# Down projection in native fp32 and its halves spread over the scan's slots by a table

## The chip, the cores and the metric

One core of a Trainium2 chip runs the whole program. The metric is the time of one execution on the device in microseconds (us). Runs of the kernel before took 1835.03 us in the median of three (1833.19 to 1837.23).

## What is computed

Four layers, one behind the other, each with a residual, on x of 4 batches of 512 rows by 512:

```
x = x + quantized_product(layernorm(x), fside, ctx)    # attention-like, int8 emulated
x = x + ffn(layernorm(x))                              # weights are lut[idx], 16 entries, inner width 1376
x = x + scan(ctx, z=layernorm(x))                      # state-space scan: 512 channels, 16 states, 512 steps
x = x + experts(layernorm(x))                          # 32 experts, top 8 of them per row
# the ffn:  h = silu(x @ lut[gate_idx].T) * (x @ lut[up_idx].T);  y = h @ lut[down_idx].T
# the scan: state = state * exp(dt * A) + dt * u * B;  y = sum over states of state * C
```

The change bears on `h @ lut[down_idx].T`, on the store of its weights and on the order of the ffn's work beside the scan.

## The kernel before

PE is TensorE, DVE VectorE, ACT ScalarE, POOL GpSimd, SP the engine that here only issues DMAs. All waits are semaphores written out by hand; each engine runs its instructions in the order of the code.

**Front block** (to 510 us). The first layer is done, and beside it the ffn's weights are looked up: 176 lookup slots, in each a one-hot of indices on DVE (L765) that PE multiplies by the table (L458). Eight slots make one of 22 *weight halves*. ACT copies a finished half from PSUM to a staging tile `front_wst` with two buffers (`evict`, L605), and SP stores it to DRAM (`store_w`, L313 to L319, two DMAs a half). Table values are split into two numbers of fp32r, a reduced form of fp32 that PE multiplies in one pass: rows 0 to 63 of the staging tile are the high parts, rows 64 to 127 the low parts, and each row has gate, up and down columns (2 KB each). POOL does a few small operations for the first layer (`scale_and_shift`, `root_of_ratio` L429, `weight_scales` L433). The block ends with a barrier of all engines.

**Scan stage** (`mix_and_experts_block`, 520 to 1183 us). It has 64 *slots*, 16 for each of the four batches. In a slot DVE makes four scans (L2392) of 128 channels by 512 steps, one for each of four states, and two products with C (L2400). Each scan needs a decay `exp(dt A)` that ACT writes to PSUM (L2057); there is one buffer, so ACT writes the next one only once a scan is done. POOL makes the product `dt u B` of four states for the next slot (L1535), PE sums the products over the states (`sum_states`, L1775, 16 matmuls with an identity; L1782 adds 4 in every fourth slot). In batches 2 and 3 POOL also sends rows to the experts (L1581).

Between these runs the ffn, of 22 *halves* a batch (128 inner columns and 256 rows each):

- `up` (PE, L1749): 24 matmuls of 128x256 for gate and up, into one of two PSUM banks `G`;
- `tanh` (ACT, L2063), then `hidden` (DVE, L2374 and L2376): the half's inner values `hf`, in fp32;
- `high_half` (ACT, L2069) rounds them to fp32r, `low_half` (DVE, L2383) subtracts that from `hf`: `hhi` and `hlo`, four buffers each (`HBUF`);
- `down` (PE, L1763): for each of two tiles of 128 rows three fp32r matmuls of 128x512 (high by high, high by low, low by high), added up in PSUM in `Dp`.

SP loads the weights again for each batch (`load_up`, `load_down`). Which half is done in which slot is given by numbers: `halves_of_slot` starts in slot 3 of a batch with two `up` halves a slot, one in slots 3, 4, 6 and 15. `downs_of_slot` has a half's `down` two slots after its `up`, none in slot 5, and in slot 6 (`Z_SLOT`) those of slots 3 and 4, at the slot's end, behind transposes. The halves formed by DVE in slot g are those whose `up` is in slot g-1; DVE's first `hidden` stands behind scan 0, its second behind scan 1, the low halves behind scan 3, ahead of the second product. In slots 0, 2, 3, 6, 7 and 8 DVE has further work, the *fillers*: moments, residuals, the gate of the batch before. PE's order in a slot is: second half of the last slot's sums, downs, ups, first half of this slot's sums. At slot 15 of batches 1 and 2 PE makes transposes for the expert stage behind the ups; ACT copies them out between its decays. Behind the last slot stand the downs that are left, the last residual (`last_residual`, L2419), and then the expert stage, to 1835 us.

Of the kernel before, what the change touches and what calls it, by code (L numbers as in the profile page):

```python
# [969 lines left out]

def halves_of_slot(g):

    b, l = divmod(g, UNITS)
    if g < 0 or b >= NB or l < FIRST_SLOT:
        return []
    done = sum(1 if k in ONE_IN else 2 for k in range(FIRST_SLOT, l))
    return [HALVES * b + done + k for k in range(1 if l in ONE_IN else 2)]


def downs_of_slot(g):  # L980

    l = g % UNITS
    if l == Z_SLOT - 1:
        return []
    early = halves_of_slot(g - 3) if l == Z_SLOT else []
    return early + halves_of_slot(g - 2)


def mix_and_experts_block(nc, d, s, out, filled, w_out, x1_out, ahead_in, ahead):
# [4 lines left out]
    with ExitStack() as ctx:  # L994
# [1045 lines left out]
        def _(act):  # L2040
# [24 lines left out]
            def high_half(i):  # L2065
                act.wait_ge(h_ready, i + 1)
                if i >= HBUF:
                    act.wait_ge(half_done, i - HBUF + 1)
# [725 lines left out]
```

## Time and profile before

| | |
|---|---|
| runs | 1835.03 us in the median, 1833.19 to 1837.23 |
| profiled execution, span from first to last instruction | 1835.6 us (the page gives no other time of it) |
| busy share of the span | PE 84%, DVE 71%, ACT 50%, POOL 44% |
| mean granted clock of TensorE | 0.903 of full speed |
| front block, scan stage, expert stage | to 510, 520 to 1183, 1183 to 1835 us |

The profile is one execution on the chip as the hardware's profiler saw it. Times are in us from its first instruction. A row of the timeline gives the start, the time of one or several instructions in a row (x and their count), the engine, the line of the kernel, what it writes and reads, and, in brackets, how long the engine stood idle before it and what ended that. Ends of matmuls are modelled: matmuls overlap at their ends, so their pace is read from one start to the next. A native fp32 matmul leaves one record a pass. `SPq` is SP issuing a DMA. A row of the windows gives a stretch and its length, then for PE, PEld (weight loads), DVE, ACT and POOL the busy time and, in brackets, the count of instructions, then TensorE's granted clock, the mean busy share of the DMA engines and what they moved.

### The profile page before, as it was taken

What the parts mean: (1) busy time and instruction counts of PE and PEld (TensorE: products, weight loads), DVE (VectorE), ACT (ScalarE), POOL (GpSimd) and SP (SyncE); (2) the same over time, 40 slices, a digit from 0 to 9 for tenths busy, and PEclk for the clock granted to TensorE, in tenths of its full rate; (3) what the DMA queues carried; (4) which work ended last, traced back from release to release, by engine and by line L of the source; (5) the groups of instructions that cost most, each with busy time, mean ns of one, the idle gap of its engine ahead of it and who ended that gap; (6) DMA issues with size and microseconds to landing.
All of it is one profiled execution on the core that took longest, in us unless ns stands there. A gap on an engine that the chain in (4) does not pass through costs nothing. (4 is left out here: it accounts for less than half of the span.)

```text
span 1835.6 us, 26417 instructions
## 1 busy us (share of the span) xinstructions
PE 1548.8 (84%) x9418; PEld 1316.3 (72%) x9426; DVE 1312.4 (71%) x1901; ACT 910.1 (50%) x1577; POOL 799.1 (44%) x485
## 2 busy tenths in 40 slices
PE   5857768678638986997799689978999999999896
PEld 4444455445428986896799579847898999989785
DVE  5776588776769989998999999744555555555452
ACT  3444544536344445354444534425666666665563
POOL 1010010010055456545679557566516676762545
PEclk9877878888769997998799789979999999999998
DMA  7988789986873491376269437759989999999876
GB/s 203 345 264 261 289 312 371 322 304 200 307 261 105 173 358 63 135 266 257 65 222 387 197 112 247 268 207 335 357 291 246 255 257 261 258 247 237 214 171 85
DMA packets 189014, 445.87 MB, mean 243 GB/s; under 512 B 42688, under 2 KB 44736, under 8 KB 178640
## 3 DMA queue, kind: packets, MB, share of 16 engines
q1 hardware_dynamic: 116112, 283.76, 46.0%
q0 software_dynamic: 31760, 74.48, 17.2%
q10 hardware_dynamic: 41008, 85.89, 12.9%
q8 instruction: 78, 1.28, 0.3%
q14 instruction: 56, 0.46, 0.1%
HBM read 246.97 MB, written 205.48 MB: 246 GB/s over the span
## 5 line engine op out<-in xcount | busy, mean ns | idle before, releaser
L1535 POOL TENSOR_TENSOR mix_st<-mix_Bb,mix_du 128x2048 f32<-128x2048 f32 x64 | 293.4, 4585 | 229.1 <-DVE mix_st L2400 208.5
L2392 DVE TENSOR_TENSOR_SCAN mix_st<-mix_YY,mix_st 128x512 f32<-128x512 f32 x256 | 311.7, 1217 | 35.1 <-ACT mix_YY L2057 34.8
L2057 ACT ACTIVATE mix_YY<-mix_dt,mix_A 128x512 f32<-128x512 f32 x256 | 177.0, 691 | 283.7 <-DVE mix_st L2392 283.5
L1614 POOL DMA_INDIRECT out_x<-moe_ys,moe_meta x130 | 209.8, 1614 | 196.9 <-ACT moe_ys L2205 106.5
L1749 PE MATMUL mix_G<-mix_xThi,mix_wup 128*128 128x256 f32 x1408 | 273.6, 291 | 15.4 <-issue 14.5
L1749 PEld LDWEIGHTS mix_G<-mix_xThi,mix_wup 128*128 128x128 f32 x1408 | 232.2, 199 | 18.5 <-issue 16.9
L1956 PE MATMUL mix_Dp<-moe_xhi,moe_whi 128*128 128x288 f32 x768 | 233.0, 303 | 2.5 <-ACT moe_xhi L2168 1.5
L1956 PE MATMUL mix_Dp<-moe_xhi,moe_wlo 128*128 128x288 f32 x768 | 227.3, 296 | 0.0
L1956 PE MATMUL mix_Dp<-moe_xlo,moe_whi 128*128 128x288 f32 x768 | 227.3, 296 | 0.0
L458 PE MATMUL front_L<-front_oh,front_pick 128*128 128x512 f32 x528 | 176.3, 471 | 45.1 <-ACT front_wst L605 28.4
L1775 PE MATMUL mix_YY<-mix_ident,mix_st 128*128 128x128 f32 x1024 | 146.5, 298 | 72.5 <-DVE mix_st L2400 72.5
L1749 PE MATMUL mix_G<-mix_xTlo,mix_wup 128*128 128x256 f32 x704 | 204.2, 290 | 0.0
L2542 DVE TENSOR_TENSOR moe_xlo<-mix_G,moe_xhi 128x512 fp32r<-128x512 f32 (+1 forms) x160 | 101.9, 638 | 139.2 <-ACT moe_xhi L2168 136.3
L1775 PEld LDWEIGHTS mix_YY<-mix_ident,mix_st 128*128 128x128 f32 x1024 | 126.7, 153 | 84.4 <-DVE mix_st L2400 47.8
L765 DVE TENSOR_SCALAR front_oh<-front_idx,front_kcol 128x1536 fp32r<-128x1536 int32 x176 | 176.6, 1048 | 14.4 <-PE front_L L458 10.5
L458 PEld LDWEIGHTS front_L<-front_oh,front_pick 128*128 128x128 f32 x528 | 108.7, 218 | 94.6 <-DVE front_oh L765 40.4
L2400 DVE TENSOR_TENSOR mix_st<-mix_st,mix_Cb 128x1024 f32<-128x1024 f32 x128 | 165.8, 1295 | 0.9
L1956 PEld LDWEIGHTS mix_Dp<-moe_xhi,moe_whi 128*128 128x128 f32 x768 | 145.2, 189 | 8.5 <-issue 2.6
L1956 PEld LDWEIGHTS mix_Dp<-moe_xlo,moe_whi 128*128 128x128 f32 x768 | 145.4, 189 | 2.3
L2532 DVE TENSOR_TENSOR moe_wlo<-moe_raw,moe_whi 128x768 fp32r<-128x768 f32 (+1 forms) x96 | 100.2, 1045 | 63.7 <-ACT moe_whi L2157 63.7
L1956 PEld LDWEIGHTS mix_Dp<-moe_xhi,moe_wlo 128*128 128x128 f32 x768 | 145.1, 189 | 0.0
L1749 PEld LDWEIGHTS mix_G<-mix_xTlo,mix_wup 128*128 128x128 f32 x704 | 140.4, 199 | 1.4
(260 smaller groups left out, 3061.5 us busy)
## 6 DMA issues: line engine op xcount, KB each, us to landing
x_by_expert<-front_zeros ACTq DMA_DIRECT2D x16, 4480.0 KB, 24.5
mix_wup<-w_halves SPq DMA_DIRECT2D x44, 1024.0 KB, 5.7
moe_raw<-in_ew SPq DMA_DIRECT2D x32, 1280.0 KB, 7.9
moe_xt<-x_by_expert SPq DMA_DIRECT2D x128, 256.0 KB, 7.6
mix_wdn<-w_halves SPq DMA_DIRECT2D x44, 512.0 KB, 7.4
front_idx<-in_idx SPq DMA_DIRECT2D x44, 384.0 KB, 8.8
w_halves<-front_wst SPq DMA_DIRECT2D x44, 384.0 KB, 7.9
mix_Bb<-bc_rows SPq DMA_DIRECT2D x16, 1024.0 KB, 10.5
```

The costliest lines, as they stand in the source:

```text
L458: last = nc.tensor.matmul(L[:, n, :], pick[:, j, :, :].rearrange("p a n -> p (a n)"), oh[:, t % OH, n * S:(n + 1) * S], start=(j == 0), st ...
L765: nc.vector.tensor_scalar(oh[:, t % OH, :], idx[:, h % 2, :], kcol[:, j:j + 1], None, ALU.is_equal).then_inc(onehot_made, 1)
L1535: nc.gpsimd.tensor_tensor(st[:, g % STBUF, :, :], Bb[:, q, :, :], du[:, k % 2, :].unsqueeze(1).to_broadcast([P, NG, S]), ALU.mult).then_in ...
L1614: pool.indirect_dma_start(out=out_rows, out_offset=bass.IndirectOffsetOnAxis(ap=meta[0:rows, e % MBUF, j, 0:1].bitcast(U32), axis=0), in_= ...
L1749: last = nc.tensor.matmul(G[:, i % 2, v, :], wup[:, j % UPBUF, part, v * D + c * P:v * D + (c + 1) * P], x[:, c, cols], start=(n == 0), st ...
L1775: last = nc.tensor.matmul(Y[:, t, :], st[:, g % STBUF, n, t * P:(t + 1) * P], ident[:, :], is_transpose=True, start=(q == 0 and n == 0 and ...
L1956: last = nc.tensor.matmul(Dp[:, m % 4, 0:HALF_U], w[:, e % 2, at:at + P], x[:, e % 2, c, cols], start=(n == 0), stop=(n == len(steps) - 1))
L2057: nc.scalar.activation(dA, dt[:, k % 2, :], ACT.Exp, scale=A[:, c, m:m + 1]).then_inc(da_ready, 1)
L2392: nc.vector.tensor_tensor_scan(r, dA, r, 0.0, ALU.mult, ALU.add).then_inc(scanned, 1)
L2400: nc.vector.tensor_tensor(r, r, Cb[:, l % GROUPS, own, :], ALU.mult).then_inc(prod_ready, 1)
L2532: nc.vector.tensor_tensor(wlo[:, e % 2, part[c]], raw[:, e % 2, part[c]], whi[:, e % 2, part[c]].bitcast(F32), ALU.subtract).then_inc(wlo_ ...
L2542: nc.vector.tensor_tensor(xlo[:, e % 2, :, at], T[:, n % 2, :].rearrange("p (c t) -> p c t", c=DC)[:, :, 0:rows], xhi[:, e % 2, :, at].bit ...
```

## The change

- The down projection takes `hf` as it is, in native fp32, against one fp32 weight: two matmuls a half in place of six. `high_half`, `low_half` and their tiles are gone.
- The down weight must then be one number. SP stores the high parts of the down columns to a new tensor `w_down` (64 rows of 2 KB, the first of now three DMAs a half); POOL adds the low parts to it in DRAM by an accumulating DMA (`add_down_low`), which waits for that store to land. ACT's `evict` of half h waits for the add of half h-2, and `load_down` and the first copies of y wait for adds too. The load of down weights has half its bytes.
- `hf` has eight buffers; `hidden` of half i waits for the `down` of half i-8.
- Two tables set the slots of `up` and `down` halves:

| slot of the batch | 3 | 4 | 5 | 6 | 7 | 8 | 9 | 10 | 11 | 12 | 13 | 14 | 15 | 16 | 17 |
|---|---|---|---|---|---|---|---|---|---|---|---|---|---|---|---|
| up, before | 1 | 1 | 2 | 1 | 2 | 2 | 2 | 2 | 2 | 2 | 2 | 2 | 1 | | |
| up, changed | 2 | 2 | 2 | 1 | 2 | 1 | 2 | 2 | 1 | 2 | 2 | 2 | 1 | | |
| down, before | | | | 2 | 2 | 1 | 2 | 2 | 2 | 2 | 2 | 2 | 2 | 2 | 1 |
| down, changed | | | | 1 | 2 | 2 | 2 | 2 | 2 | 1 | 2 | 2 | 2 | 2 | 2 |

Slots 16 and 17 are the first two of the next batch; in the last batch they stand behind the scans.

```diff
             def store_w(h):
                 i, k = divmod(h, 2)
                 sp.wait_ge(evicted, 3 * h + 3)
+                sp.dma_start(s["WD"][i][k * ROWS_H:(k + 1) * ROWS_H, :],
+                             wst[0:ROWS_H, h % 2, 2, :].bitcast(F32)).then_inc(down_high_out[h % 2], 16)
                 for q in range(2):
...
+            def add_down_low(h):
+                i, k = divmod(h, 2)
+                pool.wait_ge(down_high_out[h % 2], 16 * (h // 2) + 16)
+                pool.dma_start(s["WD"][i][k * ROWS_H:(k + 1) * ROWS_H, :], wst[ROWS_H:P, h % 2, 2, :].bitcast(F32),
+                               accum_op=ALU.add).then_inc(down_out[h % 2], 16)
...
+                if t % PAIRS == 6 and 0 < t // PAIRS <= WHALVES:
+                    add_down_low(t // PAIRS - 1)
...
                     act.wait_ge(w_out[h % 2], 32 * (h // 2))
+                    act.wait_ge(down_out[h % 2], 16 * (h // 2))
...
-ONE_IN = (3, 4, 6, 15)
+UPS_IN = {3: 2, 4: 2, 5: 2, 6: 1, 7: 2, 8: 1, 9: 2, 10: 2, 11: 1, 12: 2, 13: 2, 14: 2, 15: 1}
+DOWNS_IN = {6: 1, 7: 2, 8: 2, 9: 2, 10: 2, 11: 2, 12: 1, 13: 2, 14: 2, 15: 2, 16: 2, 17: 2}
...
-HBUF = 4
+HBUF = 8
...
                 for t in range(HT):
-                    for n, (hid, part) in enumerate(((hhi, 0), (hhi, 1), (hlo, 0))):
-                        last = nc.tensor.matmul(Dp[:, half * HT + t, :], hid[0:rows, i % HBUF, t * P:(t + 1) * P],
-                                                wdn[0:rows, j % DNBUF, part, :],
-                                                start=(h // 2 == 0 and n == 0), stop=(h // 2 == CH - 1 and n == 2))
+                    last = nc.tensor.matmul(Dp[:, half * HT + t, :], hf[0:rows, i % HBUF, t * P:(t + 1) * P],
+                                            wdn[0:rows, j % DNBUF, :], start=(h // 2 == 0), stop=(h // 2 == CH - 1))
...
             def hidden(i):
                 dve.wait_ge(tanh_ready, i + 1)
+                if i >= HBUF:
+                    dve.wait_ge(half_done, i - HBUF + 1)
...
-                for i in formed:
-                    low_half(i)
```

Lines have other numbers in the changed kernel. POOL's rows at the end of the front block, before, up to the barrier and the first product of the scan stage (`front_root` and `front_dg` serve the first layer):

```order
L429 TENSOR_TENSOR front_root<-front_ratio,front_half 128x4 [waits front_ratio_ready]
L433 TENSOR_TENSOR front_dg<-front_ident,front_xsc 128x512 [waits front_wscale_ready]
L429 TENSOR_TENSOR front_root<-front_ratio,front_half 128x2 [waits front_ratio_ready]
L433 TENSOR_TENSOR front_dg<-front_ident,front_xsc 128x512 [waits front_wscale_ready]
L162 UNCONDITIONAL_BRANCH
L1519 UNCONDITIONAL_BRANCH [waits barrier_Pool_Activation_PE_DVE_SP_gather]
L1535 TENSOR_TENSOR mix_st<-mix_Bb,mix_du 128x2048 [waits ahead_in]
```

and now, the adds being L442:

```order
L432 TENSOR_TENSOR front_root<-front_ratio,front_half 128x2 [waits front_ratio_ready]
L442 DMA w_down<-front_wst 64x512 [waits front_down_high_out1]
L436 TENSOR_TENSOR front_dg<-front_ident,front_xsc 128x512 [waits front_wscale_ready]
L442 DMA w_down<-front_wst 64x512 [waits front_down_high_out0]
L442 DMA w_down<-front_wst 64x512 [waits front_down_high_out1]
L162 UNCONDITIONAL_BRANCH
L1527 UNCONDITIONAL_BRANCH [waits barrier_Pool_Activation_PE_DVE_SP_gather]
L1543 TENSOR_TENSOR mix_st<-mix_Bb,mix_du 128x2048 [waits ahead_in]
```

Two adds, of the last two halves, now stand between POOL's last work for the front and the barrier.

PE's rows in slot 7 of batch 0, before, from the second half of the last slot's sums (L1775) over two down halves (L1763) to the next up half (L1749):

```order
L1775 MATMUL mix_YY<-mix_ident,mix_st 128x128 x7
L1763 MATMUL mix_Dp<-mix_wdn,mix_hhi 128x512 [waits late_hlo_ready,late_dn_in1]
L1763 MATMUL mix_Dp<-mix_wdn,mix_hhi 128x512
L1763 MATMUL mix_Dp<-mix_wdn,mix_hlo 128x512
L1763 MATMUL mix_Dp<-mix_wdn,mix_hhi 128x512 x2
L1763 MATMUL mix_Dp<-mix_wdn,mix_hlo 128x512
L1763 MATMUL mix_Dp<-mix_wdn,mix_hhi 128x512 [waits late_hlo_ready,late_dn_in1]
L1763 MATMUL mix_Dp<-mix_wdn,mix_hhi 128x512
L1763 MATMUL mix_Dp<-mix_wdn,mix_hlo 128x512
L1763 MATMUL mix_Dp<-mix_wdn,mix_hhi 128x512 x2
L1763 MATMUL mix_Dp<-mix_wdn,mix_hlo 128x512
L1749 MATMUL mix_G<-mix_xThi,mix_wup 128x256 [waits late_h_ready,late_up_in0]
```

and now, with L1781, L1770 and L1757 in their places:

```order
L1781 MATMUL mix_YY<-mix_ident,mix_st 128x128 [waits late_prod_ready]
L1781 MATMUL mix_YY<-mix_ident,mix_st 128x128 x7
L1770 MATMUL mix_Dp<-mix_wdn,mix_hf 128x512 [waits late_h_ready,late_dn_in0]
L1770 MATMUL mix_Dp<-mix_wdn,mix_hf 128x512
L1770 MATMUL mix_Dp<-mix_wdn,mix_hf 128x512 [waits late_h_ready,late_dn_in1]
L1770 MATMUL mix_Dp<-mix_wdn,mix_hf 128x512
L1757 MATMUL mix_G<-mix_xThi,mix_wup 128x256 [waits late_h_ready,late_up_in1]
L1757 MATMUL mix_G<-mix_xTlo,mix_wup 128x256
```

The two halves are four matmuls instead of twelve, and they wait for `hidden` on DVE instead of `low_half`. Each of these matmuls is one row here, whatever number of passes it makes.

DVE's rows in slot 6 of batch 0, before, with two halves formed (L2392 scans, L2374 and L2376 `hidden`, L2383 low halves, L2400 products):

```order
L2392 SCALAR_TENSOR_TENSOR mix_st<-mix_YY,mix_st 128x512 [waits late_da_ready,late_dbu_ready]
L2374 SCALAR_TENSOR_TENSOR mix_th<-mix_th,mix_G 128x256 [waits late_tanh_ready]
L2376 SCALAR_TENSOR_TENSOR mix_hf<-mix_th,mix_G 128x256 [waits late_dve_link]
L2392 SCALAR_TENSOR_TENSOR mix_st<-mix_YY,mix_st 128x512 [waits late_da_ready]
L2374 SCALAR_TENSOR_TENSOR mix_th<-mix_th,mix_G 128x256 [waits late_tanh_ready]
L2376 SCALAR_TENSOR_TENSOR mix_hf<-mix_th,mix_G 128x256 [waits late_dve_link]
L2392 SCALAR_TENSOR_TENSOR mix_st<-mix_YY,mix_st 128x512 [waits late_da_ready]
L2400 TENSOR_TENSOR mix_st<-mix_st,mix_Cb 128x1024 [waits late_scanned,late_c_in2]
L2392 SCALAR_TENSOR_TENSOR mix_st<-mix_YY,mix_st 128x512 [waits late_da_ready]
L2383 TENSOR_TENSOR mix_hlo<-mix_hf,mix_hhi 128x256 [waits late_hhi_ready] x2
L2400 TENSOR_TENSOR mix_st<-mix_st,mix_Cb 128x1024 [waits late_scanned,late_c_in2]
L2392 SCALAR_TENSOR_TENSOR mix_st<-mix_YY,mix_st 128x512 [waits late_da_ready,late_dbu_ready]
```

and now (L2383 scans, L2372 and L2374 `hidden`, L2391 products):

```order
L2383 SCALAR_TENSOR_TENSOR mix_st<-mix_YY,mix_st 128x512 [waits late_da_ready,late_dbu_ready]
L2372 SCALAR_TENSOR_TENSOR mix_th<-mix_th,mix_G 128x256 [waits late_tanh_ready]
L2374 SCALAR_TENSOR_TENSOR mix_hf<-mix_th,mix_G 128x256 [waits late_dve_link]
L2383 SCALAR_TENSOR_TENSOR mix_st<-mix_YY,mix_st 128x512 [waits late_da_ready]
L2372 SCALAR_TENSOR_TENSOR mix_th<-mix_th,mix_G 128x256 [waits late_tanh_ready]
L2374 SCALAR_TENSOR_TENSOR mix_hf<-mix_th,mix_G 128x256 [waits late_dve_link]
L2383 SCALAR_TENSOR_TENSOR mix_st<-mix_YY,mix_st 128x512 [waits late_da_ready]
L2391 TENSOR_TENSOR mix_st<-mix_st,mix_Cb 128x1024 [waits late_scanned,late_c_in2]
L2383 SCALAR_TENSOR_TENSOR mix_st<-mix_YY,mix_st 128x512 [waits late_da_ready]
L2391 TENSOR_TENSOR mix_st<-mix_st,mix_Cb 128x1024 [waits late_scanned,late_c_in2]
L2383 SCALAR_TENSOR_TENSOR mix_st<-mix_YY,mix_st 128x512 [waits late_da_ready,late_dbu_ready]
```

What stood between the last scan of the slot and its second product is gone; all else has its place.

## Rows read from the trace of the kernel before

**Rows 1.** windows, scan stage: length, busy us (instructions), PEclk, DMA share, GB/s

```profile
520.00:1183.00 663.00, 571.85 (x4001) 533.79 (x4002) 617.11 (x834) 299.54 (x542) 392.60 (x169) 0.90 0.57 207
```

**Rows 2.** windows, slots 8, 9, 14 and 15 of batch 1

```profile
756.12:768.02 11.90, 11.90 (x98) 11.53 (x96) 11.80 (x21) 4.63 (x9) 4.60 (x1) 1.00 0.54 185
768.02:777.16 9.14, 9.14 (x67) 8.51 (x66) 9.07 (x14) 4.66 (x9) 7.32 (x5) 1.00 0.49 147
815.37:825.64 10.27, 10.27 (x79) 9.78 (x78) 9.12 (x14) 3.99 (x8) 4.62 (x1) 1.00 0.90 340
825.64:838.59 12.95, 12.95 (x102) 12.41 (x102) 9.20 (x14) 4.58 (x10) 7.08 (x2) 1.00 0.93 331
```

**Rows 3.** timeline of PE: start, us, instructions [idle before, releaser]

```profile
800.21 0.71 PE L1763 MATMUL mix_Dp<-mix_wdn,mix_hhi 128*128 128x512 f32 x2
...
803.04 0.28 PE L1749 MATMUL mix_G<-mix_xThi,mix_wup 128*128 128x256 f32 x1
...
808.79 1.91 PE L1775 MATMUL mix_YY<-mix_ident,mix_st 128*128 128x128 f32 x16
810.46 0.70 PE L1763 MATMUL mix_Dp<-mix_wdn,mix_hhi 128*128 128x512 f32 x2
```

**Rows 4.** line L470 (ns: least, median, most); timeline of PE at L568

```profile
L470 PE MATMUL front_J<-front_ctxT,front_inT x64: 591/593/1221, 30.2 to 412.0; 128*128 128x512 f32 x64
...
131.57 1.02 PE L568 MATMUL front_Q<-front_dg,front_ones 128*128 128x512 f32 x2
132.43 0.82 PE L519 MATMUL front_Q<-front_ident,front_rw 128*128 128x128 f32 x6
```

**Rows 5.** timeline of DVE in batch 1, slots 1 and 12

```profile
689.28 1.22 DVE L2392 TENSOR_TENSOR_SCAN mix_st<-mix_YY,mix_st 128x512 f32<-128x512 f32 x1
690.60 1.23 DVE L2400 TENSOR_TENSOR mix_st<-mix_st,mix_Cb 128x1024 f32<-128x1024 f32 x1
...
802.40 1.22 DVE L2392 TENSOR_TENSOR_SCAN mix_st<-mix_YY,mix_st 128x512 f32<-128x512 f32 x1
803.54 0.73 DVE L2383 TENSOR_TENSOR mix_hlo<-mix_hf,mix_hhi 128x256 fp32r<-128x256 f32 x2
804.19 1.22 DVE L2400 TENSOR_TENSOR mix_st<-mix_st,mix_Cb 128x1024 f32<-128x1024 f32 x1
```

**Rows 6.** timeline of PE and of DVE behind the last slot

```profile
1179.11 0.71 PE L1763 MATMUL mix_Dp<-mix_wdn,mix_hhi 128*128 128x512 f32 x2
...
1183.33 0.93 PE L1799 MATMUL mix_G<-mix_ident,moe_XB 128*128 128x128 f32 x7
...
1182.16 1.28 DVE L2419 TENSOR_TENSOR mix_x<-mix_xt,mix_Dp 128x512 f32<-128x512 f32 x2 [2.76 <-PE mix_Dp L1763]
```

**Rows 7.** end of the front: timelines; landings of L317, and of its last two

```profile
482.63 1.28 SPq L317 DMA_DIRECT2D w_halves<-front_wst  x2
510.94 1.22 SPq L343 DMA_DIRECT2D x_store<-front_xt  x1
...
508.21 1.57 ACT L605 ACTIVATE front_wst<-front_L 128x512 fp32r<-128x512 f32 x3 [4.10 <-PE front_L L458]
...
514.50 4.49 POOL L1535 TENSOR_TENSOR mix_st<-mix_Bb,mix_du 128x2048 f32<-128x2048 f32 x1 [20.18 <-POOLq L63]
...
DMA to landing us min/median/max: 3.6/7.9/14.4
...
w_halves<-front_wst SPq DMA_DIRECT2D x2, 384.0 KB, 4.6
```

**Rows 8.** accumulating DMAs of POOL: L1689's issue (ns), L1625's landings

```profile
L1689 POOL DMA_DIRECT2D out_x<-late_sum x1: 1132/1132/1132, 1669.0 to 1669.0; - x1
...
DMA to landing us min/median/max: 4.4/6.7/11.6
```

**Rows 9.** timeline of PE in slot 6 of batch 1, after an idle time

```profile
744.00 0.81 PE L1763 MATMUL mix_Dp<-mix_wdn,mix_hhi 128*128 128x512 f32 x2 [1.98 <-DVE mix_y L2463]
...
748.41 0.82 PE L1775 MATMUL mix_YY<-mix_ident,mix_st 128*128 128x128 f32 x6
```

More of the change, by code:

```diff
@@ L157, in batch_at, with front_block @@
     return b if o == 0 and 0 <= b < NB else -1
-def front_block(nc, d, s, filled, w_out, x1_out, ahead_in, ahead):
+def front_block(nc, d, s, filled, w_out, down_out, x1_out, ahead_in, ahead):
     with ExitStack() as ctx:
@@ L243, in front_block @@
         lut_in = sem("lut_in")
+        down_high_out = [sem(f"down_high_out{q}") for q in range(2)]
         idx_in = [sem(f"idx_in{q}") for q in range(2)]
@@ L968, in __call__, with counted, mix_and_experts_block @@
         return h
+def counted(table, b, l):
+    done = sum(n for slot, n in table.items() if slot < l)
+    return [HALVES * b + done + k for k in range(table.get(l, 0))]
 def halves_of_slot(g):
     b, l = divmod(g, UNITS)
[L974 to L977, printed above, removed]
+    return counted(UPS_IN, b, l) if 0 <= b < NB else []
 def downs_of_slot(g):
[L982 to L989, printed above, removed]
+    b, l = divmod(g, UNITS)
+    late = counted(DOWNS_IN, b - 1, l + UNITS) if b > 0 else []
+    return late + (counted(DOWNS_IN, b, l) if b < NB else [])
+def mix_and_experts_block(nc, d, s, out, filled, w_out, down_out, x1_out, ahead_in, ahead):
     ALL = NB * UNITS
@@ L1044, in mix_and_experts_block @@
         wup = sb("wup", [P, UPBUF, 2, UPW], F32R)
-        wdn = sb("wdn", [P, DNBUF, 2, D], F32R)
+        wdn = sb("wdn", [P, DNBUF, D], F32)
         sb = Place(nc, "moe_", weight_at, half_at)
@@ L1757, in down @@
                 pe.wait_ge(dn_in[j % DNBUF], 16 * (j // DNBUF) + 16)
-                pe.wait_ge(hlo_ready, i + 1)
+                pe.wait_ge(h_ready, i + 1)
                 if h == 0 and b > 0:
@@ L2063, in tanh @@
                 nc.scalar.activation(th[:, i % 2, :], G[:, i % 2, 0, :], ACT.Tanh, scale=0.5).then_inc(tanh_ready, 1)
[L2065 to L2068, printed above, removed]
-                nc.scalar.activation(hhi[:, i % HBUF, :], hf[:, i % 2, :], ACT.Copy).then_inc(hhi_ready, 1)
             def skip_path(k):
@@ L2081, in copy_y @@
                         act.wait_ge(w_out[q], 32 * CH)
+                        act.wait_ge(down_out[q], 16 * CH)
                 if b > 1:
@@ L2244, in _ @@
                 decay(NG * g + 2)
-                for i in formed[:1]:
-                    high_half(i)
                 if q == 0 and k > 0:
@@ L2250, in _ @@
                 decay(NG * g + 3)
-                for i in formed[1:]:
-                    high_half(i)
                 aside(3)
@@ L2373, in hidden @@
                 dve.wait_ge(tanh_ready, i + 1)
+                if i >= HBUF:
+                    dve.wait_ge(half_done, i - HBUF + 1)
                 link(nc.vector.scalar_tensor_tensor(out=th[:, i % 2, :], in0=th[:, i % 2, :], scalar=1.0,
                                                     in1=G[:, i % 2, 0, :], op0=ALU.add, op1=ALU.mult))
-                nc.vector.scalar_tensor_tensor(out=hf[:, i % 2, :], in0=th[:, i % 2, :], scalar=0.5,
+                nc.vector.scalar_tensor_tensor(out=hf[:, i % HBUF, :], in0=th[:, i % 2, :], scalar=0.5,
                                                in1=G[:, i % 2, 1, :], op0=ALU.mult, op1=ALU.mult).then_inc(h_ready, 1)
-            def low_half(i):
-                dve.wait_ge(hhi_ready, i + 1)
-                if i >= HBUF:
-                    dve.wait_ge(half_done, i - HBUF + 1)
-                nc.vector.tensor_tensor(hlo[:, i % HBUF, :], hf[:, i % 2, :], hhi[:, i % HBUF, :].bitcast(F32),
-                                        ALU.subtract).then_inc(hlo_ready, 1)
             def scan(step):
@@ L2717, in build @@
     s = {
-        "W": nc.dram_tensor("w_halves", [CH, P, 2 * WCH], F32).ap(),
+        "W": nc.dram_tensor("w_halves", [CH, P, 2 * UPW], F32).ap(),
+        "WD": nc.dram_tensor("w_down", [CH, P, D], F32).ap(),
         "BC": nc.dram_tensor("bc_rows", [NB, 2 * NST, S], F32).ap(),
@@ L2731, in build @@
         w_out = [whole.enter_context(nc.semaphore(f"w_out{q}")) for q in range(2)]
+        down_out = [whole.enter_context(nc.semaphore(f"down_out{q}")) for q in range(2)]
         x1_out = whole.enter_context(nc.semaphore("x1_out"))
@@ L2737, in build @@
                  Place(nc, "mix_", XT_AT, XT_AT + 16384)("xt", [P, 2, TT, D], F32))
-        front_block(nc, d, s, filled, w_out, x1_out, ahead_in, ahead)
-        mix_and_experts_block(nc, d, s, out, filled, w_out, x1_out, ahead_in, ahead)
+        front_block(nc, d, s, filled, w_out, down_out, x1_out, ahead_in, ahead)
+        mix_and_experts_block(nc, d, s, out, filled, w_out, down_out, x1_out, ahead_in, ahead)
 def lay_out(inputs):
```

20 lines of the change are left out of this document (6 added, 14 removed).

## Prediction

> **What bounds the kernel now.** The page comes first: by its busy shares no engine bounds the whole span. The windows by stage come second. The scan stage, 520 to 1183 us, holds all that the change edits on DVE, ACT and PE: DVE works 617 of its 663 us, PE 572, POOL 393, ACT only 300 [rows 1]. So ACT's part can go at no gain, and the question is where DVE sets the pace and where PE does. The windows by slot say it, a slot being four scans, from its first scan to the next slot's [rows 2]. In slot 8 of a batch DVE is full, with fillers for the batch before. From slot 9 on DVE has 9.1 us of work a slot, while a slot with two up and two down halves lasts 10.27, PE busy in all of it at a granted clock of 1.00; DVE then waits for ACT's tanh, hence for PE's up half. So: up to slot 9 of a batch DVE sets the time, from there to its end PE.
>
> **What a down half costs on PE.** At that clock the fp32r matmuls of two halves start at 800.21 and the up halves behind them at 803.04 [rows 3]: 2.83 us for 12, 1.41 a half. Two up halves take until 808.79, 5.75 us; the 16 sums until 810.46, 1.67. Two up and two down: 1.67 + 5.75 + 2.83 = 10.25, the slot as measured [rows 2].
> The changed half is two native fp32 matmuls of 128x512. The trace has such ones: L470 stands in the code for 32 and has 64 records, so each is two passes; L568's two passes run from 131.57 to 132.43, when the next line starts [rows 4]: 0.43 a pass, 0.86 a matmul, 1.71 a half. That is 0.30 more than the trio, over 88 halves 27 us more PE work: fewer instructions, but not less PE time.
> By the rows a native matmul is 3.6 times an fp32r one (0.86 to 0.236). The Trainium skill, "FP8 and Floating Point Precision", section "TensorE Precision Notes", says that true fp32 takes four passes through the array. By that page four would stand for three, and a half would be an estimated 4/3 x 1.41 = 1.88; the sum below would be some 9 us higher. The trace shows two passes, each of less than twice the length, so I take 1.71.
>
> **The scan stage, batch by batch.**
> *DVE up to slot 9.* The low halves go. In a slot without one the product starts 1.32 us after scan 3 (689.28 to 690.60), of which 0.18 is its wait for that scan's end, as scans follow each other at 1.14 (802.40 to 803.54). With two it starts after 1.79 (802.40 to 804.19): 0.65 for the two, less the 0.18 that they cover [rows 5]. So two cost 0.47 and one 0.65 / 2 - 0.18 = 0.14; where a filler stands there as well (slots 6 to 8 of batches 1 to 3) they cost 0.65 and 0.32. One in slots 4, 5 and 7, two in 6 and 8: 0.14 + 0.14 + 0.65 + 0.32 + 0.65 = 1.9 us in batches 1 to 3 each, 1.3 in batch 0, which has no fillers. By the new table DVE forms one half more in slots 4 and 5 each, 0.8 us, into a gap in which it now waits for the next decay, and fewer later. I put that at nothing; uncovered it would cost up to 0.8 a batch.
> *PE in slots 9 to 14.* By the new table these hold ups/downs of 2/2, 2/2, 1/2, 2/1, 2/2, 2/2. A slot is 1.67 + 2.87 per up + 1.71 per down: 10.84 for 2/2, 7.96 for 1/2, 9.13 for 2/1, together 60.5. Before it is six times 10.25, 61.5. One up less (2.87) and one down less (1.41) pay for eleven dearer downs (11 x 0.30 = 3.3): 1.0 gained. DVE without low halves needs 9.14 - 0.47 = 8.67 a slot, 52 for six, so PE stays the bound.
> *Slot 15.* Its two downs are dearer by 0.6, and DVE, which works 9.20 us of the slot's 12.95 [rows 2], waits at its end for a decay, and ACT's decay for transposes that stand after these downs in PE's order: +0.6. That PE's sum rules shows in before: from the start of slot 9, 768.02, PE is busy without a gap [rows 2]; 768.02 + 61.5 = 829.5, and batch 2 starts 9.1 later, at 838.59 [rows 2].
> Together: batch 0 gains 1.3 + 1.0 and half a microsecond of waits, and gives 1.1 back at the first slot of batch 1, where the half that is formed last comes late: -1.7. Batches 1 and 2: -1.9 - 1.0 + 0.6 = -2.3 each. Batch 3 has the same, and behind its last sums four halves of 1.71 (6.84) stand where three were (1179.11 to 1183.33, 4.2), with DVE already waiting 2.76 us for them [rows 6]: +2.6, together +0.3. -1.7 - 2.3 - 2.3 + 0.3: **scan stage -6.0 us**, from -8.8 (the fourth half of the tail done before DVE asks, 1.7, and nothing given back in batch 1, 1.1) to -3 (the moved halves uncovered, 0.8 in each batch).
>
> **The front.** 22 times SP issues one more store and POOL one accumulating DMA, and ACT's evict of half h waits until the add of half h-2 has landed. The tightest is half 19: its stores go out at 482.63, and a store's median landing of 7.9, an add's issue of 1.1 and a landing of 6.7 make 498.3; the evict of half 21 starts at 508.21 [rows 7, 8]. So this wait costs nothing; it would with landings of 14.4 and 11.6.
> The last half does count. Its evict ends at 509.78; then POOL must wait for the first of its stores to land before it can issue the add, and only then does it reach the barrier to the scan stage. Now SP ends the front: its x store is issued at 510.94 and takes 1.22, to 512.16, and 2.3 us behind it the next stage starts, POOL's product at 514.50 [rows 7]. With the change POOL comes to the barrier at 509.8 + 3.6 (the quickest landing) to 4.6 (the last pair's), + 1.1 for the issue (the one direct accumulate in the trace [rows 8]): 514.5 to 515.5, 2.3 to 3.3 us later than SP did. All that follows moves by it, as the first scan hangs on loads that are issued behind the barrier. Taken: **+2.8**; bounds +1.5 (an estimate: a landing of 2.8, below the quickest, as the store is a third of the old size) and +6.5 (the median landing).
>
> **Sum.** -6.0 + 2.8 = -3.2 us. The expert stage behind 1183 us is as it was: 0. Against the profiled execution's span of 1835.6, the only time that the page gives, that is 1832.4; this span stands 0.6 above the median of the runs, 1835.03, and against that the time is **1831.8**.
>
> **Rivals.**
> A. *The front costs less, and the scan gives its upper end*: +1.5 - 8.8 = -7.3, 1827.7. For it: the store that POOL waits for is the first of three and the smallest. Against: landing and issue can't overlap.
> B. *PE runs dry and its clock falls.* Slots 6, 8 and 11 have one up half. In slot 8 PE has 7.96 us of work where DVE has 11.80 - 0.65 = 11.15 [rows 2], so PE can stand idle just ahead of slot 9, where it becomes the bound; before, its queue bridged this. After 1.98 us idle, 12 down matmuls took 744.00 to 748.41, 4.41 us instead of 2.83 [rows 9]: 1.6 lost. In three batches +4.8: 1836.6, no measurable change. Against: PE enters slot 9 with halves in hand, so a part of the 1.6 is caught up.
> C. *Slower: the last add opens the barrier late.* Its place is POOL's queue ahead of the barrier; stores take up to 14.4 us to land [rows 7], and 1 MB of x is stored beside it. At a landing of 11.5 POOL arrives at 509.8 + 11.5 + 1.1 = 522.4, +10.2, and the sum is +4.2: 1839.2. It decides from a landing of 11 on. Against: the last pair landed in 4.6.
> D. *Slower: a native matmul costs four of the fp32r ones*, 4 x 0.236 = 0.94, a half 1.88. 0.17 more for each of twelve downs a batch on PE's path, and the tail: +9 on the sum, 1841. The page's four passes would give this. Against it is every native row; for it, that none has DVE, ACT and POOL as busy beside it as in the scan.
> E. *The edit saves nothing on DVE*: the low halves' time turns into waits for the tanh, or for POOL's product. Scan +0.5, front +2.8: 1838.3.
>
> **Chances.** A measurement of this kernel can tell about 0.2% from no change, 3.7 us: faster is below 1831.4, slower above 1838.7. The forecast lies at that bound. It has 0.55, for 1829 to 1835, of which 0.29 is faster and 0.26 no change. A 0.14, faster. B 0.12, no change. C 0.08 and D 0.05, slower. E 0.06, half of it slower. Faster 0.43, no change 0.41, slower 0.16. The range goes from 1825, below A by what batch 0 may give beyond 1.7, to 1839 at C; D and the ends of A, C are left out.
>
> **What would show it.** In the changed profile: four passes in a down half, 0.43 apart at a clock of 1.00; slots of 2/2 at 10.84; DVE's slots without fillers at 8.67 up to slot 8; its waits for the tanh still there from slot 10; 6.8 us of downs behind the last sums; POOL's last add issued between 513.4 and 514.5, and its first product 2.3 to 3.3 us past 514.50. The prediction is wrong if the first product starts before 515.5 or past 521, if a pass is not 0.43, or if the granted clock falls below 1.00 in slots 9 to 15.

## The result: 0.4% slower, and the profile after

The changed kernel takes 1843.51 us in the median of 8 runs (1838.74 to 1847.91), the kernel before 1835.5 in its 8 runs beside them: a ratio of 1.0043, 95% interval 1.0031 to 1.0056, so 8 us or 0.4% slower. The prediction was 1831.8, 1825 to 1839, with a chance of 0.16 for slower. The changed kernel's profiled execution (1841.45 us, span 1839.7) is 4.1 us longer than that of before: its scan stage ends 9.5 later, and its expert stage is 5.4 shorter, of which more below.

A table made from the timelines' first scans says where the time went. A batch lasts from its first scan to the next one's, the fourth to the start of PE's transposes for the experts (1183.33 before, 1192.78 after):

| us | first scan | batch 0 | batch 1 | batch 2 | batch 3 | scan stage |
|---|---|---|---|---|---|---|
| before | 520.17 | 151.4 | 167.0 | 170.3 | 174.4 | 663.2 |
| after | 525.42 | 149.8 | 167.5 | 172.0 | 178.0 | 667.4 |
| forecast, change | +2.8 | -2.8 | -1.2 | -2.3 | +0.3 | -6.0 |
| measured, change | +5.3 | -1.6 | +0.5 | +1.7 | +3.6 | +4.2 |

(The forecast's 1.1 that batch 0 gives back at the first slot of batch 1 stands under batch 1 here.)

**The terms that held.** Windows of the changed kernel: the scan stage, then slots 8 and 9 of batch 1, slot 15 of batch 0 and slot 15 of batch 1 (columns as in rows 1 and 2):

```profile
525.42:1192.78 667.36, 587.50 (x3827) 489.87 (x3827) 588.62 (x747) 270.12 (x453) 380.92 (x174) 0.93 0.53 190
760.83:772.06 11.23, 9.60 (x62) 7.45 (x61) 11.13 (x19) 3.97 (x7) 4.53 (x1) 1.00 0.33 111
772.06:780.74 8.68, 8.54 (x51) 6.63 (x52) 7.78 (x10) 3.29 (x5) 6.15 (x5) 1.00 0.60 202
664.30:675.23 10.93, 10.93 (x74) 9.02 (x73) 8.56 (x11) 3.32 (x6) 4.65 (x1) 1.00 0.80 319
828.95:842.76 13.81, 13.81 (x100) 11.84 (x99) 8.64 (x11) 3.91 (x8) 8.20 (x2) 1.00 0.84 303
```

DVE's busy time in the stage fell by some 28 us against [rows 1], and slot 8 lasts 11.23 where it lasted 11.90, slot 9 8.68 where it lasted 9.14 [rows 2]. PE, with 587 us instead of 572, is dearer, as forecast; the slot of 10.93 is PE's, with no gap. Timeline of PE in it, two downs and two ups between two rows of sums, and timeline of DVE at the end of slot 9, batch 1:

```profile
658.18 1.91 PE L1781 MATMUL mix_YY<-mix_ident,mix_st 128*128 128x128 f32 x16
659.92 3.60 PE L1770 MATMUL mix_Dp<-mix_wdn,mix_hf 128*128 128x512 f32 x8
...
669.11 1.91 PE L1781 MATMUL mix_YY<-mix_ident,mix_st 128*128 128x128 f32 x16
```

```profile
778.27 1.22 DVE L2383 TENSOR_TENSOR_SCAN mix_st<-mix_YY,mix_st 128x512 f32<-128x512 f32 x1
779.60 1.23 DVE L2391 TENSOR_TENSOR mix_st<-mix_st,mix_Cb 128x1024 f32<-128x1024 f32 x1
```

From 659.92 to 669.11 are 9.19 us; less the two ups' 5.75 [rows 3] that is 3.44 for the eight records of two halves: two records a matmul, 0.43 each, as forecast. DVE's product follows its scan after 1.33 us, as in a slot without low halves [rows 5].

**What the front cost.** End of the front in the changed kernel: timelines of SP, POOL and DVE, and the landing of the DMA that POOL issued last:

```profile
510.17 1.25 SPq L320 DMA_DIRECT2D w_halves<-front_wst  x2
511.47 0.58 SPq L346 DMA_DIRECT2D x_store<-front_xt  x1
520.87 0.35 SPq L1381 DMA_DIRECT2D mix_A<-in_alog  x1
...
512.59 0.82 POOL L442 DMA_DIRECT2D w_down<-front_wst  x1 [2.87 <-DMA w_down<-front_wst]
520.90 4.49 POOL L1543 TENSOR_TENSOR mix_st<-mix_Bb,mix_du 128x2048 f32<-128x2048 f32 x1 [7.48 <-POOLq L63]
...
525.42 1.23 DVE L2383 TENSOR_TENSOR_SCAN mix_st<-mix_YY,mix_st 128x512 f32<-128x512 f32 x1 [15.14 <-POOL mix_st L1543]
...
w_down<-front_wst POOLq DMA_DIRECT2D x1, 128.0 KB, 5.6
```

POOL was earlier than forecast: its add went out at 512.59 and was issued by 513.41 (514.5 to 515.5 had been assumed). Yet the next stage starts at 520.87, where it started at 514.50 [rows 7]. The add landed at 512.59 + 5.6 = 518.2, and 2.7 us behind that the barrier opens. SP's store of x, 1 MB, held nothing: before, it landed at 510.94 + 7.4 = 518.3, 3.8 us after the stage had started. The trace has no row that says what POOL waits for between 513.41 and the barrier; that it is its own transfer is tried below.

**What slot 12 cost.** The other new rows are waits of DVE that were short or absent before. Slot 12 of batch 2 in the changed kernel: timelines of SP, ACT and DVE, and the landing of SP's store:

```profile
961.42 0.32 SPq L1347 DMA_DIRECT2D mix_wup<-w_halves  x1
961.78 0.43 SPq L1356 DMA_DIRECT2D mix_wdn<-w_down  x1
962.26 0.43 SPq L1360 DMA_DIRECT2D out_x<-mix_x  x1
...
973.90 0.81 ACT L2131 ACTIVATE mix_x<-mix_x,mix_nmr,mix_rstd 128x512 f32<-128x512 f32 x1 [4.04 <-DMA out_x<-mix_x]
974.62 0.67 ACT L2063 ACTIVATE mix_YY<-mix_dt,mix_A 128x512 f32<-128x512 f32 x1
...
975.33 1.23 DVE L2383 TENSOR_TENSOR_SCAN mix_st<-mix_YY,mix_st 128x512 f32<-128x512 f32 x1 [4.55 <-ACT mix_YY L2063]
...
out_x<-mix_x SPq DMA_DIRECT2D x1, 1024.0 KB, 11.6
```

This is read backwards. DVE waits 4.55 us for a decay; ACT was late with it because ahead of it stands the normalisation, in place, of the rows of the batch before (batch 1) for the experts, which must wait until these rows are stored in `out`; the store landed at 962.26 + 11.6 = 973.9; and SP issued it at 962.26 because in its queue it stands behind slot 10's weight loads. The same rows of SP in the kernel before:

```profile
954.88 0.52 SPq L1338 DMA_DIRECT2D mix_wup<-w_halves  x1
955.45 0.61 SPq L1347 DMA_DIRECT2D mix_wdn<-w_halves  x1
956.10 0.60 SPq L1352 DMA_DIRECT2D out_x<-mix_x  x1
```

The store follows a load that waits until an up half is read. SP issues a pair's load in the slot of the second half of the pair two before. In the old table that half was slot 10's first; in the new one, 2, 2, 2, 1, 2, 1, 2, 2, it is slot 10's second, and PE is later with it by a half. So the store moved from 956.10 to 962.26. Slot 12 starts at nearly the same time in both, 967.28 before and 967.70 now; before, the store had landed by then (956.10 + 11.3 = 967.4). The waits at slot 12 are 2.10, 4.55 and 5.06 us in batches 1 to 3; before they were 0.41, none and 0.79.

**The tail** cost what was forecast. Behind the last sums, timelines of PE and DVE:

```profile
1185.91 7.04 PE L1770 MATMUL mix_Dp<-mix_wdn,mix_hf 128*128 128x512 f32 x16
1192.78 0.39 PE L1805 MATMUL mix_G<-mix_ident,moe_XB 128*128 128x128 f32 x2
...
1191.26 1.28 DVE L2410 TENSOR_TENSOR mix_x<-mix_xt,mix_Dp 128x512 f32<-128x512 f32 x2 [6.04 <-PE mix_Dp L1770]
```

Four halves take 6.87 us (6.84 was forecast), where three took 4.2, and DVE waits 6.04 us for them instead of 2.76 [rows 6].

### The profile page after: what moved, and what is told of

It reads as the page before. It is cut to its first block and busy times, and to the rows that moved or that the text cites. A ratio compares the mean times of both kernels' runs of the same rounds, so it can differ in the third digit from the quotient of the medians.

```text
span 1839.7 us, 25849 instructions
## 1 busy us (share of the span) xinstructions
PE 1558.8 (85%) x9242; PEld 1269.2 (69%) x9250; DVE 1284.4 (70%) x1813; ACT 881.9 (48%) x1489; POOL 811.2 (44%) x507
## 5 line engine op out<-in xcount | busy, mean ns | idle before, releaser
L2383 DVE TENSOR_TENSOR_SCAN mix_st<-mix_YY,mix_st 128x512 f32<-128x512 f32 x256 | 311.9, 1218 | 53.5 <-ACT mix_YY L2063 38.1
L1757 PE MATMUL mix_G<-mix_xThi,mix_wup 128*128 128x256 f32 x1408 | 285.1, 299 | 17.7 <-issue 16.3
L1757 PEld LDWEIGHTS mix_G<-mix_xThi,mix_wup 128*128 128x128 f32 x1408 | 229.6, 197 | 27.9 <-issue 27.9
L1757 PE MATMUL mix_G<-mix_xTlo,mix_wup 128*128 128x256 f32 x704 | 202.7, 288 | 0.0
L1781 PE MATMUL mix_YY<-mix_ident,mix_st 128*128 128x128 f32 x1024 | 138.1, 287 | 65.9 <-DVE mix_st L2391 65.9
L1781 PEld LDWEIGHTS mix_YY<-mix_ident,mix_st 128*128 128x128 f32 x1024 | 120.5, 147 | 78.5 <-DVE mix_st L2391 45.9
L2391 DVE TENSOR_TENSOR mix_st<-mix_st,mix_Cb 128x1024 f32<-128x1024 f32 x128 | 161.8, 1264 | 5.6 <-DVE mix_st L2383 0.5
L1770 PE MATMUL mix_Dp<-mix_wdn,mix_hf 128*128 128x512 f32 (+1 forms) x352 | 161.1, 599 | 3.9 <-DVE mix_y L2454 3.9
```

The source lines that it names most:

```text
L1757: last = nc.tensor.matmul(G[:, i % 2, v, :], wup[:, j % UPBUF, part, v * D + c * P:v * D + (c + 1) * P], x[:, c, cols], start=(n == 0), st ...
L1770: last = nc.tensor.matmul(Dp[:, half * HT + t, :], hf[0:rows, i % HBUF, t * P:(t + 1) * P], wdn[0:rows, j % DNBUF, :], start=(h // 2 == 0) ...
L1781: last = nc.tensor.matmul(Y[:, t, :], st[:, g % STBUF, n, t * P:(t + 1) * P], ident[:, :], is_transpose=True, start=(q == 0 and n == 0 and ...
L2383: nc.vector.tensor_tensor_scan(r, dA, r, 0.0, ALU.mult, ALU.add).then_inc(scanned, 1)
L2391: nc.vector.tensor_tensor(r, r, Cb[:, l % GROUPS, own, :], ALU.mult).then_inc(prod_ready, 1)
```

## The experiments

The table has all of them; each is the changed kernel with one edit, unless it says otherwise. Times are medians, each ratio is to the kernel before beside it.

| | us | ratio, 95% interval | first scan | scan stage |
|---|---|---|---|---|
| changed | 1843.5 | 1.0043, 1.0031 to 1.0056 | 525.42 | 667.4 |
| e1 no adds | 1833.6 | 0.9988, 0.9977 to 0.9998 | 520.41 | 665.5 |
| e5 last add on DVE | 1836.7 | 1.0023, 1.0004 to 1.0042 | 521.65 | 666.1 |
| e10 copies, not adds | 1840.5, one run | | 522.57 | 666.8 |
| e2 store early | 1835.7 | 1.0002, 0.9991 to 1.0013 | 526.37 | 659.8 |
| e4 old table | 1856.1 | 1.0113, 1.0096 to 1.0130 | 524.59 | 680.9 |
| e6 both, e2 and e5 | 1828.2 | 0.9968, 0.9955 to 0.9980 | 519.80 | 660.0 |
| e7 both, and another table | 1809.6 | 0.9864, 0.9843 to 0.9885 | 519.79 | 641.0 |
| e9 kernel before, another table | 1824.1 | 0.9946, 0.9927 to 0.9964 | 516.98 | 653.0 |

**e1: no adds.** The theory is that POOL does not pass a barrier while its own transfer is in flight.

```diff
-                if t % PAIRS == 6 and 0 < t // PAIRS <= WHALVES:
-                    add_down_low(t // PAIRS - 1)
...
-                             wst[0:ROWS_H, h % 2, 2, :].bitcast(F32)).then_inc(down_high_out[h % 2], 16)
+                             wst[0:ROWS_H, h % 2, 2, :].bitcast(F32)).then_inc(down_out[h % 2], 16)
```

> The changed kernel without POOL's 22 accumulating DMAs: SP's store of the high parts alone counts as the down weight (the low parts of the down weights are left out). Theory: in the changed kernel POOL issues the last add at 512.59 and the barrier opens at 520.87, 2.7 us behind the add's landing of 5.6, so POOL does not pass the barrier before its own transfer has landed. Then without adds the next stage starts at 514.5 to 515.5 as in the kernel before, the first scan at 520 to 521 instead of 525.42, and the whole is 5 us shorter than the changed kernel, 1838.5. Rival: the front is longer since three stores and the waits of the evicts slow it; then the first scan stays past 524 and the time stays at 1843.

The next stage started at 515.43, the first scan at 520.41: theory. The median fell by 9.9, twice what the first scan shows and 5 more than was expected. The profiled execution fell by 5.4: the first scan is 5.0 earlier, the scan stage 1.9 shorter, the expert stage 1.5 longer. What the rest of the median's fall is stays open.

**e5: the last half's add on DVE.** It keeps all that is computed. POOL's last add is then that of half 20, which lands before SP is done.

```diff
...
-                if t % PAIRS == 6 and 0 < t // PAIRS <= WHALVES:
+                if t % PAIRS == 6 and 0 < t // PAIRS < WHALVES:
...
+            dve.wait_ge(evicted, 3 * WHALVES)
+            nc.vector.tensor_tensor(wst[0:ROWS_H, 1, 2, :].bitcast(F32), wst[0:ROWS_H, 1, 2, :].bitcast(F32),
+                                    L[ROWS_H:P, 2, :], ALU.add).then_inc(evicted, 1)
...
+            sp.wait_ge(evicted, 3 * WHALVES + 1)
+            sp.dma_start(s["WD"][CH - 1][ROWS_H:2 * ROWS_H, :],
+                         wst[0:ROWS_H, 1, 2, :].bitcast(F32)).then_inc(ahead_in, 16)
...
```

> The changed kernel, where the last of the 22 halves has its high and low down parts added by DVE (one tensor_tensor of 64x512 behind its last work in the front) and stored by SP; POOL's last add is then that of half 20. Theory (the barrier waits for POOL's own transfer to land): the add of half 20 goes out at 508.9 and lands at 512, SP's last store ends at 512.7, so the next stage starts at 515, the first scan is at 520.5 to 521.5, and the whole is 4 us shorter than the changed kernel: 1839.5. Rival as for the kernel without adds: the first scan stays past 524.

Timelines of DVE, SP and POOL:

```profile
510.57 0.69 DVE L918 TENSOR_TENSOR front_wst<-front_wst,front_L 64x512 f32<-64x512 f32 x1
...
511.97 0.62 SPq L401 DMA_DIRECT2D w_down<-front_wst  x1
514.72 0.34 SPq L1390 DMA_DIRECT2D mix_A<-in_alog  x1
...
508.68 0.85 POOL L446 DMA_DIRECT2D w_down<-front_wst  x1 [12.99 <-DMA w_down<-front_wst]
517.13 4.49 POOL L1552 TENSOR_TENSOR mix_st<-mix_Bb,mix_du 128x2048 f32<-128x2048 f32 x1 [7.60 <-DMA w_down<-front_wst]
```

SP passes the barrier at 514.72, 2.1 us behind its own last issue: theory. POOL's product starts 2.4 later, for a reason of the experiment: the store's semaphore is one that the product waits for. e6 counts it on another one, and its first scan is at 519.80.

**e10: copies instead of adds.** Only `accum_op=ALU.add` is taken out.

> The changed kernel, where POOL's 22 DMAs copy the low parts over the high ones instead of adding them (the high parts of the down weights are lost). Theory: the barrier waits for any transfer of POOL's own queue, added or copied; the next stage starts 2 to 3 us behind the last one's landing, past 519, and the first scan is at 524 to 526. Rival: only an accumulating transfer (which reads and writes) is waited for or is slow enough to matter; then the next stage starts at 514.5 to 516, as SP's 1 MB of x in flight there does not hold it either.

Timelines of POOL and of SP, and POOL's last landing:

```profile
509.54 0.54 POOL L442 DMA_DIRECT2D w_down<-front_wst  x1 [2.88 <-DMA w_down<-front_wst]
518.05 4.49 POOL L1543 TENSOR_TENSOR mix_st<-mix_Bb,mix_du 128x2048 f32<-128x2048 f32 x1 [7.97 <-POOLq L63]
...
508.84 0.60 SPq L346 DMA_DIRECT2D x_store<-front_xt  x1
518.01 0.35 SPq L1381 DMA_DIRECT2D mix_A<-in_alog  x1
...
w_down<-front_wst POOLq DMA_DIRECT2D x1, 128.0 KB, 5.8
```

509.54 + 5.8 = 515.3, and the stage starts 2.7 later at 518.01, as with the add, though SP had issued its last DMA by 509.44. It came earlier than the theory's "past 519" since the whole front ran 3 us ahead; the distance to the landing is what decides. So a plain copy in POOL's queue holds the barrier like an add.

**e2: the finished rows' store ahead of the loads.**

```diff
+                if l == 10 and b > 0:
+                    store_x3(b - 1)
                 while ups < NB * CH and 2 * (ups - UPBUF) + 1 in halves_of_slot(g):
...
                 if l == 10:
-                    if b > 0:
-                        store_x3(b - 1)
```

> The changed kernel, with SP's store of the finished rows (out_x<-mix_x) in slot 10 put ahead of that slot's weight loads instead of behind them. Theory: the waits of 2.10, 4.55 and 5.06 us of DVE for a decay in slot 12 of batches 1 to 3 come from ACT, which waits for that store to land before it may overwrite the rows; SP issued it late (962.26 instead of 956.10 in batch 2), behind a load that waits for an up half. Then these waits go, batches 2 and 3 get about 3 to 4 us shorter, batch 1 one, and the whole is 1835 (-8). Rival: from slot 9 on PE sets the time anyway, and the wait moves to the tanh; then less than 2 us are gained.

Timelines of SP and DVE in batch 2:

```profile
951.68 0.43 SPq L1360 DMA_DIRECT2D out_x<-mix_x  x1
961.77 0.32 SPq L1347 DMA_DIRECT2D mix_wup<-w_halves  x1
...
971.52 1.22 DVE L2383 TENSOR_TENSOR_SCAN mix_st<-mix_YY,mix_st 128x512 f32<-128x512 f32 x1 [0.41 <-ACT mix_YY L2063]
```

The store now goes out 10 us ahead of the next load, and 4.55 us of waiting become 0.41. The median fell by 7.9, as the theory had it. Batch 2 now takes 168.0, 2.3 less than before, which is the forecast's -2.3.

**e4: the old table.** It tells what the native matmuls cost without the spread.

```diff
-UPS_IN = {3: 2, 4: 2, 5: 2, 6: 1, 7: 2, 8: 1, 9: 2, 10: 2, 11: 1, 12: 2, 13: 2, 14: 2, 15: 1}
-DOWNS_IN = {6: 1, 7: 2, 8: 2, 9: 2, 10: 2, 11: 2, 12: 1, 13: 2, 14: 2, 15: 2, 16: 2, 17: 2}
+UPS_IN = {3: 1, 4: 1, 5: 2, 6: 1, 7: 2, 8: 2, 9: 2, 10: 2, 11: 2, 12: 2, 13: 2, 14: 2, 15: 1}
+DOWNS_IN = {6: 2, 7: 2, 8: 1, 9: 2, 10: 2, 11: 2, 12: 2, 13: 2, 14: 2, 15: 2, 16: 2, 17: 1}
```

> The changed kernel with the slots of the kernel before: ups 3:1 4:1 5:2 6:1 7 to 14:2 15:1, downs 6:2 7:2 8:1 9 to 16:2 17:1, all else as changed. Theory (PE sets the time from slot 9 on): slots 9 to 14 are 6 x 10.84 = 65.0 instead of 60.5 on PE, so each batch is 4 to 5 us longer than in the changed kernel, the tail 1.7 shorter, the whole 1857 to 1862; the store in slot 10 goes out earlier again, which gives some 5 us back: 1852 to 1857. Rival: the table is what costs time in the change, by the store's delay and the longer tail; then this kernel is at 1843 or below.

1856.1 is in the theory's range. Six slots of two and two are 65 us on PE instead of 61.5, and the scan stage is 17.7 us longer than before though DVE has less to do: from slot 9 on PE sets the time. The table is what pays for the native matmuls.

**e6: both repairs.** e2's edit and e5's, the latter with the store counted on `w_out`.

> The changed kernel with both earlier edits: the finished rows' store ahead of slot 10's weight loads, and the last half's parts added by DVE, so that POOL has no transfer under way at the barrier; the store of that sum now counts on a semaphore that only the last weight loads wait for (before, POOL's first product waited for it too, 517.13 instead of 514.7). Theory: two separate losses, 7.9 and 6.8 us as measured apart, so 1843.5 - 14.7 = 1829, some 6 below the kernel before, which is what the scan stage's edit by itself is worth. Rival: PE's sum from slot 9 on absorbs part of the store's gain once the start is earlier: 1833 to 1835.

1828.2, 6.1 us below the kernel before: the two losses are separate (7.9 + 6.8 = 14.7 of forecast, 15.3 measured). But its scan stage is only 3.2 us shorter than before, where the prediction had -6.0, so the expectation's "which is what the scan stage's edit by itself is worth" did not hold.

**e7: another table on e6.** If PE's sum from slot 9 on sets the time, halves must leave these slots.

```diff
...
+UPS_IN = {3: 2, 4: 2, 5: 2, 6: 2, 7: 2, 8: 2, 9: 2, 10: 1, 11: 2, 12: 1, 13: 2, 14: 2}
+DOWNS_IN = {6: 2, 7: 1, 8: 2, 9: 2, 10: 1, 11: 1, 12: 2, 13: 1, 14: 2, 15: 2, 16: 3, 17: 3}
```

> As e6_both, with another table: ups two each in slots 3 to 9, then 1, 2, 1, 2, 2 in slots 10 to 14 and none in 15; downs 2, 1, 2, 2, 1, 1, 2, 1, 2, 2 in slots 6 to 15 and 3 each in 16 and 17. Theory (PE sets the time from slot 9 on, by 1.67 + 2.87 per up + 1.71 per down): slots 9 to 14 need 54.2 us on PE instead of 60.5, slot 15 5.1 instead of 8.0, so PE is hardly above DVE's 8.67 a slot; each batch gains 6 to 9 us, the tail loses 3.4 with six downs behind the scans: 1800 to 1808. Rival: DVE waits for the tanh, ACT and POOL's products and not for PE's sum; then the gain against e6_both is below 8 us.

1809.6, 1.4% faster than before; the gain over e6, 18.6 us, is a little below the theory's 20 to 28 and far above the rival's 8. Windows of slots 11 to 14 of batch 2:

```profile
941.78:950.91 9.13, 9.13 (x69) 8.07 (x68) 8.23 (x10) 3.23 (x6) 8.34 (x4) 1.00 1.03 376
950.91:960.01 9.10, 8.93 (x57) 6.78 (x54) 8.93 (x12) 6.58 (x11) 8.36 (x6) 1.00 0.46 168
960.01:969.18 9.17, 9.03 (x66) 8.08 (x67) 8.27 (x9) 3.29 (x5) 8.35 (x4) 1.00 0.95 331
969.18:978.30 9.12, 9.12 (x59) 7.21 (x58) 8.95 (x12) 3.76 (x8) 8.33 (x4) 1.00 1.00 336
```

PE, DVE and POOL are all near full there. In batches 1 and 3 such slots take 8.7.

**e9: the kernel before with another table,** and e2's edit. It asks whether the spread needs native matmuls. The tables replace the two slot functions and their constants.

```diff
...
+UPS_IN = {3: 1, 4: 1, 5: 2, 6: 2, 7: 2, 8: 2, 9: 2, 10: 2, 11: 1, 12: 2, 13: 2, 14: 2, 15: 1}
+DOWNS_IN = {6: 2, 7: 2, 8: 2, 9: 2, 10: 2, 11: 2, 12: 2, 13: 1, 14: 2, 15: 1, 16: 1, 17: 3}
...
```

> The kernel before (three fp32r matmuls, high and low halves, four buffers, no accumulating DMA), with the store of the finished rows ahead of slot 10's loads and another table: ups 1, 1, 2 in slots 3 to 5, two each in 6 to 10, then 1, 2, 2, 2, 1 in 11 to 15; downs two each in 6 to 12, then 1, 2, 1, 1, 3 in 13 to 17. It asks whether spreading the halves needs the native matmuls at all. Theory: PE's sum of slots 9 to 14 falls from 61.5 to 57.2 and slot 15's by 1.4, one down more behind the scans costs 1.4: 4 x 5.7 - 1.4 = 21 at most, DVE's low halves (9.13 a slot, 54.8 for six) keep it to 12 to 18: 1817 to 1823. Rival: with four buffers the halves wait for downs and nothing is gained: 1835.

1824.1, just outside the theory's 1817 to 1823. Its scan stage is 10.2 us shorter than before, less than half of e7's 22.2. With this table the cheaper matmuls don't win: with four buffers for high and low halves no more than four halves can be formed ahead of slot 6, and DVE's slots stay at 9.13. That eight buffers for the trio would close the gap wasn't tried; they have no room beside the tiles that stand there.

## Why the prediction was wrong, step by step

- **What bounds the kernel** held: DVE up to slot 9, PE from there (e4, e7).
- **A down half at 1.71** held: two records a matmul, 0.43 each, 1.72 a half. So rival D is out: it put a native matmul at four times an fp32r one, 0.94, and a half at 1.88. What does not follow is that a record is a pass, as the prediction has it. At a granted clock of 1.00, the level of 2.4 GHz, 0.86 us are some 2064 periods, four for each of the 512 columns. The Trainium skill ("FP8 and Floating Point Precision", section "TensorE Precision Notes") has four passes for true fp32. The trace does not speak against that; two records only don't count them.
- **DVE up to slot 9** held in batches 2 and 3: slot 9 came 1.9 and 2.2 us earlier in the batch, 1.9 forecast. In batch 1 it came 0.4 later; 1.05 of that is the forecast loss at slot 0, but 1.1 is slot 4, which went from 9.68 to 10.82: "I put that at nothing", on the halves formed earlier, failed there, and the 0.8 that was kept as its bound was nearly right. In that slot DVE works 0.8 us more than before (9.65, was 8.87), and its idle time did not shrink by it but grew by 0.4. In batches 2 and 3 the slot did not get longer (10.89 and 10.88, were 10.93 and 10.92). In batch 0 it lost 0.7. Slots 3 and 4 of batch 1 in the windows of the changed kernel:

```profile
708.45:718.72 10.27, 6.21 (x29) 5.84 (x30) 9.31 (x11) 5.76 (x9) 6.04 (x5) 0.52 0.00 0
718.72:729.54 10.82, 10.82 (x93) 10.82 (x92) 9.65 (x12) 6.21 (x12) 7.10 (x3) 0.98 0.27 98
```

PE starts its ups in slot 3 at the lower clock (0.52 of full speed over the slot), and is busy through slot 4 without a gap, so DVE waits there 0.55 us for the tanh.
- **PE in slots 9 to 14** held as a sum (10.93 for 2/2, 10.84 forecast). In e6, where the store is out of the way, slots 9 to 15 of batches 0 to 2 change by -1.1, +0.1 and -0.5 us against before, and -1.0, -0.4 and -0.4 had been forecast. What failed is the conclusion "so PE stays the bound" with nothing else in the way. The sum left out SP: the change leaves SP's order in this stage as it was, but its loads hang on the table, and a store stands behind one of them. Waits of 11.7 us at slot 12 in three batches came of that; e2 prices them at 7.9. The prediction read PE, DVE, ACT and POOL from slot 9 on and not SP's queue, whose order shows the store behind the loads.
- **The front, +2.8,** was right in its place and failed in its mechanism: "only then does it reach the barrier" was taken for the issue of the add. POOL passes the barrier only when its transfer has landed, +6.4 at the next stage's start and +5.3 at the first scan. The term had the store's landing and the add's issue, and not the add's landing of 5.6. Rival C had the barrier late by a store's landing, not by the add's own. The sign set for this, a first product past 521, just failed to show: it started at 520.90.
- **The expert stage, 0,** was not quite so. From the end of the scan stage to the end of the span it took 652.3 us in before's profile and 652.8 in e9's, the two with three fp32r matmuls, and 646.2 to 649.9 in all eight profiles with native ones (646.9 in the changed kernel's). Its code is the same in all ten, so the change seems to bring 2 to 7 us there that no term had. No run tries why, and the cause stays open.
- **Rival B** did not come as it was put: PE enters slot 9 of every batch at a granted clock of 1.00. But in slot 12 of batch 2 PE is busy for 12.45 of 14.33 us, and in slot 13 behind it the granted clock is 0.81. So one of the prediction's signs of being wrong did show, behind the wait for the store and not behind a slot with one up half; in e6 slots 9 to 15 all have 1.00.
- The range's upper end, C, was 4.5 us too low: it had room for a late barrier, and none for a second loss beside it.

Put together: -3.2 was forecast and +8.0 measured. Two steps of the prediction failed: nothing but PE was thought to stand in slots 9 to 15, where the store cost 7.9 (e2), and the front had 2.8 for what became 5.3. Without the two losses (e6) the time is 6.1 below before. That this is the forecast's scan term of -6.0 is luck: in e6's profile the scan stage gains 3.2, and the expert stage, for which 0 was forecast, 5.6. Of the 2.8 that the scan stage lacks, 1.8 are in batch 1, where slot 4 lost its 1.1, and 0.8 in batch 0.

## What to carry to other kernels

When a change re-times work on one engine, walk every queue whose waits hang on that work, the DMA issuer's first: what stands behind a wait there moves with it, even if no line of it is edited. Before a transfer is given to an engine that ends at a barrier, ask what that engine must wait for, and give the last one to another. And before dearer instructions are put on the engine that sets the time, spread its work by the sums of each slot: between e6 and e7 only the table differs, and it is worth three times what e6 gains on the kernel before.
